# Decoder layer: value rows of 288 elements with the low part at element 160, and the second output tile of a bank at column 256

### What is the reference?

```python
x = x + attn(layernorm(x))
x = x + experts(layernorm(x), ids, ctx, ctx, ctx)
x = x + ffn(layernorm(x))

def attn(x):                       # B=4, N=512, 16 heads of 128
    xn = layernorm(x) * g_norm
    q = l2norm(16 * heads(xn @ Wq)) * 4
    k, v = split(xn @ Wkv)         # one head each
    k = l2norm(k) * 4
    p = softmax(q @ k.T)
    return layernorm(heads_back(p @ v) @ Wout) * g_out
```

### What does the change do?

A row of V grows from 260 to 288 elements, and the low part moves from element 130 to element 160. In an output bank of 512 columns the second tile moves from column 129 to column 256. Matmuls, their order, shapes and waits stay.

```diff
@@ -68,7 +68,7 @@
         QTOKR = sb("QTOKR", [P, 2, 1024], F16)
         KTOK = sb("KTOK", [P, 1024], F16)
         KT = sb("KT", [P, 2, 1024], F16)
-        V = sb("V", [P, 2, NT, 260], F16)
+        V = sb("V", [P, 2, NT, 288], F16)
         OTOK = sb("OTOK", [P, 2, 1024], F16)
         OS = sb("OS", [P, 2, D], F32)
         ROWB = sb("ROWB", [P, 2, ROW], F32)
@@ -250,10 +250,10 @@
             return QB[:, :] if j < PAIRS - 2 else O[:, (j % 2) * 512:(j % 2 + 1) * 512]
 
         def o_half(bank):
-            return O[:, bank * 512:bank * 512 + 258].rearrange("p (a n) -> p a n", n=129)
+            return O[:, bank * 512:(bank + 1) * 512].rearrange("p (a n) -> p a n", a=2)[:, :, 0:129]
 
         def o_tile(t):
-            a = (t // 2) * 512 + (t % 2) * 129
+            a = (t // 2) * 512 + (t % 2) * 256
             return O[:, a:a + 128]
 
         def split_products(o, lh, ll, rh, rl, first, last):
@@ -640,7 +640,7 @@
                         a = j * N + t * P
                         nc.tensor.matmul(o, ph(g)[:, a:a + P], V[:, b % 2, j, 0:129], start=j == 0,
                                          stop=False)
-                        nc.tensor.matmul(o[:, 0:128], ph(g)[:, a:a + P], V[:, b % 2, j, 130:258],
+                        nc.tensor.matmul(o[:, 0:128], ph(g)[:, a:a + P], V[:, b % 2, j, 160:288],
                                          start=False, stop=False)
                         last = nc.tensor.matmul(o, pl(g)[:, a:a + P], V[:, b % 2, j, 0:129], start=False,
                                                 stop=j == NT - 1)
@@ -1256,7 +1256,7 @@
             def value_low(n):
                 b, j = divmod(n, 2)
                 dve.wait_ge(v_hi, n + 1)
-                nc.vector.tensor_tensor(V[:, b % 2, 2 * j:2 * j + 2, 130:258],
+                nc.vector.tensor_tensor(V[:, b % 2, 2 * j:2 * j + 2, 160:288],
                                         kvf(n).rearrange("p (a n) -> p a n", n=256)[:, :, 128:256],
                                         V[:, b % 2, 2 * j:2 * j + 2, 0:128], ALU.subtract).then_inc(v_lo, 1)
```

### What did one profiled run look like?

The page is one execution under the profiler, slowest core; times in us unless marked ns, Lnnn a source line. Parts: engine busy times, 40 slices in busy tenths (PEclk is TensorE's granted clock), DMA queues, the critical chain, the costliest instruction groups (busy, mean ns, idle before and its releaser), DMA issues.

```text
span 948.8 us, 19284 instructions
## 1 busy us (share of the span) xinstructions
PE 921.1 (97%) x6651; PEld 524.7 (55%) x6651; DVE 704.2 (74%) x1543; ACT 618.0 (65%) x1574; POOL 331.0 (35%) x455
## 2 busy tenths in 40 slices
PE   5999999999999999999999999999999999999995
PEld 4466666655666655665665665566544444444442
DVE  6799978687886777787767767678575468877784
ACT  3877777776777765776666666676402269988672
POOL 3577957322342313333232323131042012322222
PEclk9999999999999999999999999999999999999999
DMA  9646656667866564554635444446975998544352
GB/s 239 156 106 121 136 112 105 152 181 188 199 178 157 150 140 100 135 123 112 123 79 124 105 113 101 110 115 142 229 197 143 219 194 168 121 95 95 88 134 73
DMA packets 303680, 131.87 MB, mean 139 GB/s; under 512 B 273184, under 2 KB 277792, under 8 KB 303584
## 3 DMA queue, kind: packets, MB, share of 16 engines
q1 hardware_dynamic: 299504, 117.25, 55.5%
q0 software_dynamic: 4080, 13.39, 4.0%
HBM read 42.76 MB, written 21.51 MB: 68 GB/s over the span
## 4 chain that ended last, share of the span: by engine, by line
PE 84%; DVE 5%; ACT 2%; issue 2%; SPq 1%; DMA 1%; POOL 1%; DVEq 0%; ACTq 0%; POOLq 0%
PE S L262 7%; PE S L260 7%; PE S L261 7%; PE O L643 6%; PE O L641 6%; PE O L645 6%; PE QB L260 6%; PE QB L261 6%; PE QB L262 6%; PE OUTB L261 5%; PE OUTB L260 5%; PE OUTB L262 5%; PE S L770 4%; PE OUTB L804 4%; PE O L740 1%
## 5 line engine op out<-in xcount | busy, mean ns | idle before, releaser
L641 PE MATMUL O<-V,P 128*128 128x129 f16 x1024 | 178.9, 219 | 1.3 <-DVE P L1290 1.2
L643 PE MATMUL O<-V,P 128*128 128x128 f16 x1024 | 179.1, 221 | 0.0
L645 PE MATMUL O<-V,P 128*128 128x129 f16 x1024 | 178.9, 218 | 0.0
L1288 DVE CAST P<-P 128x1024 bf16<-128x1024 f32 x128 | 93.8, 733 | 110.1 <-ACT P L946 109.9
L1290 DVE TENSOR_TENSOR P<-P 128x1024 f16<-128x1024 f32 x128 | 160.7, 1256 | 4.4
L946 ACT ACTIVATE P<-S,cst 128x1024 f32<-128x1024 f32 x128 | 142.6, 1115 | 28.3 <-PE S L262 26.5
L1657 POOL TENSOR_SCALAR qst<-qs 128x4 f32<-128x4 f32 x64 | 14.8, 231 | 342.5 <-ACT junk L929 342.5
L929 ACT ACTIVATE junk<-QB 128x128 bf16<-128x128 f32 x208 | 54.7, 278 | 102.0 <-PE QB L262 102.0
L957 ACT ACTIVATE OTOK<-O,rd 128x128 f16<-128x128 f32 x256 | 80.8, 376 | 43.1 <-DVE rd L1295 39.4
L641 PEld LDWEIGHTS O<-V,P 128*128 128x128 bf16 x1024 | 98.5, 96 | 9.5 <-DVE P L1290 2.3
L643 PEld LDWEIGHTS O<-V,P 128*128 128x128 bf16 x1024 | 99.2, 97 | 7.2
(11 more groups left out here) (282 smaller groups left out, 1995.4 us busy)
## 6 DMA issues: line engine op xcount, KB each, us to landing
SIDE<-in_L_ffn_w_dram SPq DMA_DIRECT2D x64, 256.0 KB, 2.8
OTA<-sorted_rows SPq DMA_DIRECT2D x4, 1028.0 KB, 6.6
OTA<-in_L_attn_Wq_dram SPq DMA_DIRECT2D x4, 1024.0 KB, 7.2
SIDE<-in_L_attn_Wout_dram SPq DMA_DIRECT2D x16, 256.0 KB, 3.0
SIDE<-in_ctx_dram SPq DMA_DIRECT2D x16, 256.0 KB
ctx_split<-SIDE SPq DMA_DIRECT2D x16, 256.0 KB
ROWB<-in_x_dram SPq DMA_DIRECT2D x16, 256.0 KB, 3.2
w_tern<-SIDE SPq DMA_DIRECT2D x32, 128.0 KB
```

What stands on the lines that cost most here:

```text
L641: nc.tensor.matmul(o, ph(g)[:, a:a + P], V[:, b % 2, j, 0:129], start=j == 0, stop=False)
L643: nc.tensor.matmul(o[:, 0:128], ph(g)[:, a:a + P], V[:, b % 2, j, 130:258], start=False, stop=False)
L645: last = nc.tensor.matmul(o, pl(g)[:, a:a + P], V[:, b % 2, j, 0:129], start=False, stop=j == NT - 1)
L1288: nc.vector.tensor_copy(ph(g)[:, cols], P32[:, cols]).then_inc(p_hi, 1)
```

### How fast was the old version?

| | before |
|---|---|
| time, median of 3 runs | 951.36 us (950.12 to 952.41) |
| span of the profiled execution | 948.8 us |
| TensorE busy | 921.1 us (97%) |
| VectorE, ScalarE, GpSimd busy | 704.2, 618.0, 331.0 us |
| mean granted TensorE clock | 0.998 |
| chain that ended last | PE 84%, DVE 5%, ACT 2%, issue 2% |
| value matmuls in that chain (lines 641, 643, 645) | 6% each |

### What happened to the run time?

New time over old: 0.9965, so close to no change.

The changed kernel takes 948.86 us (median of 19 runs, 945.76 to 952.18). The kernel before, on the same chips, takes 952.16 us (19 runs, 948.75 to 956.38). The ratio is 0.9965 with a 95% interval of 0.9951 to 0.9978: 0.22% to 0.49% less, 3.3 us at the middle.

A forecast was written before the change was run, and what follows sets the result against it. TensorE, busy 97% of the span, was taken as the bound. Line 643's 1,024 times 2.5 ns gave 2.5 us, taken as 2.3, with the output bank at nothing: 949.0 us, range 946.2 to 951.7 us.

The forecast's parts named there:

- TensorE bounds the attention steps: Score, value and output matmuls: TensorE busy 97% of the span, no gap, so each nanosecond off a value matmul shortens the run.
- At most 4.8 us to be had: All 3,072 value matmuls: 3.7 ns over their columns against 2.1 for 512-column ones; the 1.6 ns excess bounds the gain.
- Line 643 carries the excess: 128-column value matmul: lasts 221 ns against 219 and 218 for lines 641 and 645; reaching 218.5 saves 2.5 us.
- The forecast gain of 2.3 us: Line 643: 1,024 times 2.5 ns is 2.5 us, taken as 2.3 because part may be an artefact of modelled ends.
- A multiple of 64 bytes: Line 643's low part in V: moved from byte 260 to 320, it begins on such a multiple; aligned start may save 2.5 us.
- The output bank priced at nothing: Second tile of an output bank, moved from column 129 to column 256: claimed to gain or cost nothing.
- The rival: Short matmuls' own weight loads cause the excess; wider strides slow output-bank reads in 64 steps: near 953 us; no separate chance.

### Why the prediction came out right, and where its steps were off

The main cause of the gain: the 128 low elements of a value row, the moving operand of the 128-column matmul of line 643, began 4 or 12 bytes past a multiple of 16, and now begin on one. With everything else of the change kept and the low part alone put back to byte 260 of its row, the 48 value matmuls of a step took 2.737 us instead of 2.707, against 2.750 before the change. So the start of the low part accounts for 30 of the 43 ns of a step, 1.9 of the 2.7 us that the traces show over 64 steps. The rest is the column of the second output tile (9 ns of a step when it is moved alone, 6 when the value rows are already moved) and some 4 ns that came with the longer rows. The timed runs do not separate these layouts (ratio 0.9986, 0.9967 to 1.0005, with the low part put back, against 0.9965, 0.9951 to 0.9978); the division is the traces'. The timed gain, 3.3 us with an interval of 2.1 to 4.7 (0.9978 and 0.9951 of 952.16), holds the 2.7 us.

- **TensorE bounds the attention steps, so what a value matmul saves the run saves.** Right. Both traces run from scores to values to outputs without a gap in the step read, and from the first to the last value matmul the trace became 2.7 us shorter, as much as the sum of the value stretches (176.8 to 174.1 us).
- **At most 4.8 us to be had, from 1.6 ns over the 512-column excess for each of 3,072 matmuls.** The bound held, but it was too wide: starts rounded to 0.01 us had put a 512-column matmul at 215.5 ns, and to the nanosecond it takes 215.8 before and after, 2.5 over its 213.3 ns of columns at 2.4 GHz (the granted clock of the stretch read is 1.00). A value matmul took 57.3 ns before, 3.7 over its 53.6, so the excess was 1.2 ns and the bound 3.7 us. It is now 2.707 / 48 = 56.4 ns, 2.8 over: 0.9 of the 1.2 ns went, and 2.7 us came.
- **Line 643 carries the excess, since it lasted longer with a column fewer.** Right as to the line. The size came out near in part by luck: the forecast took 2.5 ns off its mean duration, and that fell by 2 ns (221 to 219), while lines 641 and 645 grew from 219 and 218 to 220. The modelled durations share out the delay among neighbours. From start to start the triplet of lines 641, 643 and 645 went from 56.83 + 59.18 + 55.84 = 171.85 ns to 56.67 + 55.83 + 56.67 = 169.17 ns, and 2.7 ns times 1,024 is the 2.7 us. The forecast gain of 2.3 us fell short of this, and of the 3.3 us timed. That its time of 949.0 us met 948.86 is luck: it was taken from a median of 951.36 us before, and the longer series has 952.16.
- **A multiple of 64 bytes was named as what line 643 gains.** The condition is weaker. With rows of 528 bytes and the low part at byte 272 of them, all starts on multiples of 16 and most not of 64, the step took 2.707 us, as with the change; with the low part 8 bytes earlier it took 2.738 us. The Trainium skill, page SBUF — State Buffer, section Specifications (TRN2), states that SBUF has 16-byte cachelines and that each cross to a new line pays a penalty. By the 16 bytes of it the traces agree, 2.707 against 2.738 us; how a read is cut up inside, no run here shows.
- **The output bank priced at nothing.** Too low. Its move alone took a step from 2.750 to 2.741 us, and with the values aligned from 2.713 to 2.707: 0.4 to 0.6 us in all. The timed runs with the bank alone moved show no difference (ratio 1.0005, 0.9989 to 1.0022). With the bank unmoved and the values aligned the extra time sits in line 645 of the second tile, 57.5 ns to the next start against 56.7 in the first tile. Why column 129 costs that is not settled: no run tried another column.
- **The rival: the excess belongs to short matmuls as such, and the wider stride slows the reads of the output bank.** Of the excess only 0.3 of 1.2 ns stayed with the short matmuls (2.8 less 2.5). Slower reads did not occur: the reciprocals that read both tiles' sums mean 162 ns before and after, ScalarE's copies 376 and 377 ns, VectorE's low parts 342 and 342 ns.

After the change the 128-column matmul follows the rule of the Trainium skill, page TensorE: Matmul & The Clock Gate, section "Wait — 56ns, not 53.3ns?", which gives 55.6 ns for 128 columns and 215.7 for 512 back to back at the full clock. The traces agree, with 55.8 ns for line 643 on an aligned start and 215.8 for a score matmul; before, line 643 took 59.2 ns. The 129-column matmuls around it take 56.7 ns, 0.8 more for one column, where a column at 2.4 GHz is 0.4; why is not shown.

### What carries over to other kernels?

Where TensorE runs short matmuls back to back, begin the moving operand (the one TensorE streams) on a multiple of 16 bytes: here a 128-column float16 operand that missed it cost about 2 ns of a matmul of 56, and, with the same output bank, rows of 264 elements with the low part at 136 bought in the traces all that 288 and 160 did, for 8 bytes a row instead of 56. Look for it in the trace as a matmul with fewer columns that lasts longer than its neighbours, and sum it from start to start over the group, since modelled durations pass the delay around. An effect of 0.3% is below what a single profiled span shows; compare the stretch itself.

### What did the runs show that was not expected?

With the low part at element 132 of the old rows, line 643 alternates by block between 60.0 and 55.0 ns to the next start, as its bytes fall 8 or 0 past a multiple of 16. A low part off that multiple costs more than a column: with it alone put back, a triplet of value matmuls took 1.9 ns more (30 ns over the 16 triplets of a step), while a 129-column matmul takes 0.8 ns more than a 128-column one when all starts are aligned. And the high parts, 129 columns at a multiple of 520 or of 576 bytes, hardly care: with the low part at byte 260 in both, the wider rows changed a step only from 2.741 to 2.737 us. A count would fit both, but no run tests it: the 256 bytes of a low part touch 16 stretches of 16 bytes when they begin on a multiple of 16 and 17 otherwise, while the 258 bytes of a high part touch 17 in either row.
